# Attention in two halves of 512 tokens, each with its own diagonals, in an adaLN block on one core

## The diff under test

The attention runs in two halves of 512 tokens. Each half has a diagonal of its own of 32 KB a partition, with k first and v after it, and its own regions for the staged k, q and v, and for the softmax (40 KB each, where one had 72 KB). Of k and q, each half sends 8 transfers of 128 KB, where the kernel before had 4 of 256 KB; of v, 4 of 256 KB a half, where it had 4 of 512 KB in all. The q diagonal is 16 KB, shared by the halves, and is cleared at the start. The number of score and context products is as before. x is loaded in 16 transfers in place of 8, with the tokens in another order, and read again in two transfers. The three weights have regions of their own. The remaining modulation rows come in four transfers of 1 MB, the last two through one buffer that DVE must have read first. PE's new order is: modulation, h of half 0, k 0 with the transposes of wq in it, q 0, h of half 1, v 0, two products of k 1, modulation and gate rows, two products of k 1, scores 0, q 1, v 1, scores 1, contexts 0, the LoRA weights' products, context transposes 0, contexts 1, and then the feed-forward blocks, with context transposes 1 after the first of them.

The core of the diff (in most parts below only the new lines and those that stay are shown):

```diff
+        wm_attn_r = at("wm_attn", 0, 2 * W)
+        x_r = [at("x0", 16, NH), at("x1", 32, NH)]
+        wk_nat_r = at("wk_nat", 24, W)
+        wq_nat_r = at("wq_nat", 40, W)
+        wv_nat_r = at("wv_nat", 48, W)
+        h_full = at("h_full", 56, NH)
...
+        diag = [at("diag0", 0, SLOT * H * GP), at("diag1", 32, SLOT * H * GP)]
...
+        q2_r = at("q2", 64, STACK * H * GP)
+        ctx_r = at("ctx_c", 64, NH)
+        b_t_r = at("b_t", 72, W)
+        stage_k0, stage_v0, lb_nat_r = at("k0", 80, NH), at("v0", 80, NH), at("lb_nat", 80, W)
+        stage_q0, stage_k1, la_nat_r = at("q0", 88, NH), at("k1", 88, NH), at("la_nat", 88, W)
...
+        wm_sum = at("wm_sum", 96, W)
+        wm_next = at("wm_next", 104, W)
...
+        stage_q1, stage_v1 = at("q1", 144, NH), at("v1", 152, NH)
+        xres_r = [at("xres0", 144, NH), at("xres1", 152, NH)]
+        a_cat_r = at("a_cat", 184, IC * NB * 2 * rank)
+        steps = [at("steps0", 96, (NCH + 1) * CH), at("steps1", 160, (NCH + 1) * CH)]
...
+            def load_x(j):
+                for a in range(STACK):
+                    sp.dma_start(xn[j // NBH][GP * a:GP * (a + 1), j % NBH, :], x_abg[j, a]).then_inc(x_in[j], 16)
...
+            for c, dst in ((0, wm_sum), (1, wm_next)):
+                sp.dma_start(dst, wm[:, c, 2 * hid:6 * hid]).then_inc(wm_rest_in[c], 16)
             sp.dma_start(bs_nat, lora_bs.rearrange("(c p) r -> p c r", p=P)).then_inc(lsh_in, 16)
...
+            def to_diagonal(rows, dst, done):
+                for s in range(SLOT):
+                    for a in range(STACK):
+                        sp.dma_start(dst(s, a), rows[:, s, a, :]).then_inc(done, 16)
+            def k_to_diagonal(k):
+                sp.wait_ge(diag_zero, SLOT * (k + 1))
+                sp.wait_ge(*emptied("k", (k + 1) * IC - 1))
+                to_diagonal(k_sa[k], lambda s, a: diag_s[k][row(s, a):row(s, a) + D, s, :], k_diag_in[k])
+            def q_to_diagonal(k):
+                sp.wait_ge(q2_zero, STACK)
+                sp.wait_ge(*emptied("q", (k + 1) * IC - 1))
+                to_diagonal(q_sa[k], lambda s, a: q2_a[row(s, a):row(s, a) + D, a, :], q_diag_in[k])
+            def v_to_diagonal(k):
+                sp.wait_ge(psum_written, written("scores", (k + 1) * NSH - 1))
+                sp.wait_ge(*emptied("v", (k + 1) * IC - 1))
+                for b in range(SIDE):
+                    for a in range(STACK):
+                        q = b * STACK + a
+                        sp.dma_start(diag_s[k][H * q:H * (q + 1), q, :],
+                                     v_q[k][:, a * SIDE + b, :]).then_inc(v_diag_in[k], 16)
+            k_to_diagonal(0)
...
             for n in range(NG):
                 for c in range(IC):
                     sp.dma_start(gate_col[rank * n:rank * (n + 1), c * NB:(c + 1) * NB],
                                  gate[:, NG * c + n].partition_broadcast(rank),
                                  allow_slow_non_contiguous=True).then_inc(gate_in, 16)
+            for c in (2, 3):
+                sp.wait_ge(wm_used, c - 1)
+                sp.dma_start(wm_next, wm[:, c, 2 * hid:6 * hid]).then_inc(wm_rest_in[c], 16)
+                if c == 2:
+                    q_to_diagonal(0)
+            sp.dma_start(bias_bc[:], bias.partition_broadcast(P)).then_inc(bias_in, 16)
+            sp.wait_ge(psum_written, written("v", IC - 1))
+            sp.dma_start(chunked(kern_nat), kern.rearrange("(c p) n -> p c n", p=P)).then_inc(kern_in, 16)
             sp.wait_ge(ga_ready, 1)
             sp.dma_start(as_nat[0:rank, :], lora_as[:, :]).then_inc(lsh_in, 16)
+            k_to_diagonal(1)
+            v_to_diagonal(0)
+            q_to_diagonal(1)
+            sp.wait_ge(v_diag_in[0], 16 * QUAD)
             for c in range(IC):
                 sp.dma_start(lb_nat[:, c, :].rearrange("p (n r) -> p n r", r=rank),
                              lora_b[:, c * P:(c + 1) * P, :].rearrange("n p r -> p n r")).then_inc(lb_in, 16)
+            sp.wait_ge(k_diag_in[1], 16 * SLOT * STACK)
             sp.dma_start(la_nat, lora_a.rearrange("(c n) r i -> (n r) c i", n=NG)).then_inc(la_in, 16)
+            sp.wait_ge(q_diag_in[1], 16 * SLOT * STACK)
+            sp.dma_start(xr[0], x_rows[:, 0:NBH, :]).then_inc(x_again[0], 16)
+            v_to_diagonal(1)
+            sp.wait_ge(v_diag_in[1], 16 * QUAD)
+            sp.dma_start(xr[1], x_rows[:, NBH:NB, :]).then_inc(x_again[1], 16)
...
+            for a in range(STACK):
+                nc.gpsimd.memset(q2_a[:, a, :], 0.0).then_inc(q2_zero, 1)
...
+            take_lo(0)
             pool.wait_ge(psum_written, written("wk_t", IC - 1))
-            clear(2)
-            clear(3)
-            take_lo(range(IC, IC + 2))
+            clear(0)
+            take_lo(1)
             pool.wait_ge(psum_written, written("h_t", 2 * IC - 1))
-            clear(0)
-            pool.wait_ge(h_split, IC + 2)
-            pool.wait_ge(h_split_end, 2)
+            pool.wait_ge(h_split, 2 * IC)
             clear(1)
...
+            shift_rows(NCH)
+            shift_rows(NCH + 1)
+            normalise_rows(NCH)
+            shift_rows(NCH + 2)
+            normalise_rows(NCH + 1)
+            shift_rows(NCH + 3)
+            normalise_rows(NCH + 2)
+            gate_ctx(0, 2)
+            normalise_rows(NCH + 3)
+            gate_ctx(2, 2)
+            gate_ctx(4, 2)
+            gate_ctx(6, 2)
...
+            act.wait_ge(k_diag_in[0], 16 * SLOT * STACK)
+            for i in range(IC):
+                project_v(i)
+            act.wait_ge(q_diag_in[0], 16 * SLOT * STACK)
             for i in range(IC, 2 * IC):
                 project("k", i, k_n, 0)
...
+            def add_modulation(c):
+                dve.wait_ge(wm_rest_in[c], 16)
+                nc.vector.scalar_tensor_tensor(out=wm_sum, in0=wm_next, scalar=silu[:, 2 * IC + c:2 * IC + c + 1],
+                                               in1=wm_sum, op0=ALU.mult, op1=ALU.add).then_inc(wm_used, 1)
+                dve.wait_ge(wm_used, c)
+            dve.wait_ge(wm_rest_in[0], 16)
+            link(nc.vector.tensor_scalar(wm_sum, wm_sum, silu[:, 2 * IC:2 * IC + 1], None, ALU.mult))
+            add_modulation(1)
             for i in range(IC):
+                take_lo("wv_t", i, wv_hi, wv_lo)
+            add_modulation(2)
+            add_modulation(3)
...
+            take("mod_attn", 0)
+            pe.wait_ge(silu_ready, 1)
+            for c in range(IC):
+                mod_parts(c)
             pe.wait_ge(ident_made, 1)
+            pe.wait_ge(xn_ready, NBH - len(XN_ACT))
+            pe.wait_ge(xn_by_act, len(XN_ACT))
             h_t(0)
             pe.wait_ge(wk_in, 16 * IC)
             weight_t("wk_t", wk_nat, range(IC))
             for c in range(IC):
+                if c == 2:
+                    pe.wait_ge(wq_in, 16 * IC)
+                    weight_t("wq_t", wq_nat, range(IC))
                 pe.wait_ge(h_split, c + 1)
                 pe.wait_ge(*emptied("wk_t", c))
                 for o in range(IC):
+                    ins = project_part(take("k", o) if c == 0 else bank("k", o), 0, o, c, wk_hi, wk_lo)
                     if c == IC - 1:
                         ins.then_inc(psum_written, 1)
             pe.wait_ge(*emptied("wq_t", IC - 1))
             for i in range(2):
                 project("q", i, wq_hi, wq_lo)
+            pe.wait_ge(wv_in, 16)
+            weight_t("wv_t", wv_nat, range(IC))
+            for i in range(2, IC):
+                project("q", i, wq_hi, wq_lo)
+            pe.wait_ge(xn_ready, XN_DVE)
+            h_t(1)
+            pe.wait_ge(*emptied("wv_t", IC - 1))
+            for i in range(IC):
+                project("v", i, wv_hi, wv_lo)
+            pe.wait_ge(h_split, 2 * IC)
+            for i in range(IC, IC + 2):
+                project("k", i, wk_hi, wk_lo)
+            pe.wait_ge(ones_made, 1)
+            pe.wait_ge(wm_used, IC - 1)
+            dst = take("mod_ffn", 0)
+            for n in range(2 * IC):
+                ins = nc.tensor.matmul(dst[:, n:n + 1], wm_sum[:, hid + n * P:hid + (n + 1) * P], ones[:, 0:1],
+                                       start=True, stop=True)
+            ins.then_inc(psum_written, 1)
             gate_rows("gate_attn", 0)
             gate_rows("gate_ffn", 3 * hid)
+            for i in range(IC + 2, 2 * IC):
+                project("k", i, wk_hi, wk_lo)
+            def scores(k):
+                pe.wait_ge(k_diag_in[k], 16 * SLOT * STACK)
+                pe.wait_ge(q_diag_in[k], 16 * SLOT * STACK)
+                for s in range(NSH):
+                    dst = take("scores", k * NSH + s)
+                    for n in range(GB):
+                        for side in range(SIDE):
+                            g = side * NG2 + s * GB + n
+                            r = slice(side * STACK * H, (side + 1) * STACK * H)
+                            ins = nc.tensor.matmul(dst[r, n * P:(n + 1) * P].rearrange("p (e c) -> p e c", c=IC),
```

(167 more changed lines are left out.)

509 lines of the change are left out of this document (211 added, 298 removed).

## What the kernel has to compute

```python
# x: [1, 1024, 512], H = 32 heads, D = 16; all float32
mod = (silu(c) @ wmod).reshape(6, 512)          # sa, ca, ga, sb, cb, gb
ga, gb = sign(ga) * max(|ga|, 0.25), sign(gb) * max(|gb|, 0.25)
h = layernorm(x) * (1 + ca) + sa
q, k, v = (h @ w.T + b for w, b in ((wq, bq), (wk, bk), (wv, bv)))   # each [1024, 32, 16]
scores = einsum('shd,std->sht', q, k) / sqrt(16)                     # per token, heads x heads
context = einsum('sht,std->shd', softmax(scores), v).reshape(1024, 512)
x = x + ga * context
h = layernorm(x) * (1 + cb) + sb
# the 1024 tokens in 8 blocks of 128; each block has a mix of 16 LoRAs and one shared LoRA
out = x + gb * (h @ kernel + bias + lora(h, A_eff[block], B_eff[block]) + lora(h, A_shared, B_shared))
```

## The kernel as it stood

| | before |
|---|---|
| time, median of 2 (lowest to highest) | 227.37 us (227.09 to 227.65) |
| the profiled execution's own time | 225.04 us |
| its span in the profile | 223.1 us |
| PE busy (matrix products) | 187.8 us, 84% |
| PE weight loads busy | 154.5 us, 69% |
| DVE / ACT / POOL busy | 133.0 / 97.4 / 104.6 us |
| mean granted TensorE clock | 0.946 of full speed |
| DMA: packets, bytes | 29375, 27.89 MB |

### One profiled run, no edit

The page is one execution under the profiler, slowest core; times in us unless marked ns, Lnnn a source line. Parts: engine busy times, 40 slices in busy tenths (PEclk is TensorE's granted clock), DMA queues, the critical chain, the costliest instruction groups (busy, mean ns, idle before and its releaser), DMA issues.

```text
span 223.1 us, 3157 instructions
## 1 busy us (share of the span) xinstructions
PE 187.8 (84%) x1242; PEld 154.5 (69%) x1242; DVE 133.0 (60%) x192; ACT 97.4 (44%) x166; POOL 104.6 (47%) x66
## 2 busy tenths in 40 slices
PE   0189939799999999999999665699459799999995
PEld 0187729688878888888999544599356367777774
DVE  2978985999438000000498998453839987975231
ACT  4317006934512224445765555654700475455530
POOL 1006955743800500000489998779540259745440
PEclk9996985999999999999999959999959999999999
DMA  5999996116997199992982799498000032411121
GB/s 157 402 278 290 335 424 201 1 1 83 116 118 113 44 92 84 89 77 37 155 299 81 110 121 118 77 333 187 5 0 0 12 82 60 132 47 47 55 75 62
DMA packets 29375, 27.89 MB, mean 125 GB/s; under 512 B 16144, under 2 KB 20496, under 8 KB 28720
## 3 DMA queue, kind: packets, MB, share of 16 engines
q1 hardware_dynamic: 29360, 27.69, 61.2%
HBM read 17.20 MB, written 2.10 MB: 86 GB/s over the span
## 4 chain that ended last, share of the span: by engine, by line
PE 63%; DVE 13%; DMA 12%; POOL 4%; SPq 3%; ACT 2%; issue 2%; ACTq 0%; DVEq 0%
PE ps L925 13%; PE ps L927 12%; PE ps L926 12%; PE ps L997 9%; DMA diag<-v 8%; PE ps L915 6%; DMA wk_nat<-in_L_attn_wk_dram 4%; PE ps L1082 4%; DVE xres L855 3%; PE ps L1038 2%; POOL ctx_c L493 2%; DVE mv L705 2%; POOL kern_nat L487 2%; DVE stats L700 2%; PE ps L1062 2%
## 5 line engine op out<-in xcount | busy, mean ns | idle before, releaser
L814 DVE TENSOR_REDUCE rmax<-steps 128x32 f32<-128x1024 f32 x8 | 9.5, 1184 | 36.3 <-ACT steps L517 36.3
L456 POOL TENSOR_TENSOR steps<-steps,rmax 128x1024 f32<-128x1024 f32 x8 | 15.6, 1948 | 33.0 <-DVE rmax L814 33.0
L925 PE MATMUL ps<-hT_lo,wA_hi 128*128 128x512 f32 x64 | 26.4, 412 | 1.9 <-issue 1.5
L926 PE MATMUL ps<-hT_hi,wA_lo 128*128 128x512 f32 x64 | 25.5, 399 | 0.0
L927 PE MATMUL ps<-hT_hi,wA_hi 128*128 128x512 f32 x64 | 25.4, 397 | 0.0
L997 PEld LDWEIGHTS ps<-diag,q 128*64 128x64 f32 x256 | 19.1, 254 | 0.4 <-issue 0.4
L997 PE MATMUL ps<-diag,q 128*64 128x128 f32 x256 | 19.3, 313 | 0.0
L915 PE MATMUL ps<-ident,x 128*128 128x128 f32 x32 | 7.3, 422 | 14.1 <-ACT x L550 10.4
L508 POOL TENSOR_TENSOR b_lo<-b_cat,b_hi 64x512 fp32r<-64x512 f32 x8 | 10.5, 1308 | 16.8 <-ACT b_hi L630 16.8
L423 POOL TENSOR_TENSOR hT_lo<-h_full,hT_hi 128x512 fp32r<-128x512 f32 x6 | 7.8, 1295 | 22.4 <-DVE hT_hi L756 22.4
L915 PEld LDWEIGHTS ps<-ident,x 128*128 128x128 f32 x32 | 6.5, 226 | 14.5 <-issue 10.4
(11 more groups left out here) (122 smaller groups left out, 454.0 us busy)
## 6 DMA issues: line engine op xcount, KB each, us to landing
wm_rest<-in_L_wmod_dram SPq DMA_DIRECT2D x1, 4096.0 KB, 16.0
x<-_attn_hidden_states_dram SPq DMA_DIRECT2D x8, 256.0 KB, 6.7
wm_attn<-in_L_wmod_dram SPq DMA_DIRECT2D x4, 512.0 KB, 6.2
diag<-k SPq DMA_DIRECT2D x8, 256.0 KB, 11.6
q<-q SPq DMA_DIRECT2D x8, 256.0 KB, 11.3
diag<-v SPq DMA_DIRECT2D x4, 512.0 KB, 12.1
xres<-_attn_hidden_states_dram SPq DMA_DIRECT2D x1, 2048.0 KB, 10.0
out_dram<-xres SPq DMA_DIRECT2D x7, 256.0 KB, 2.0
```

The lines of the kernel that those rows point to most:

```text
L456: nc.gpsimd.tensor_tensor(s_rows[:, c], s_rows[:, c], rmax[:, c % 2 * RCH:(c % 2 + 1) * RCH].unsqueeze(2).to_broadcast([P, RCH, H]), ALU.s ...
L925: nc.tensor.matmul(dst, a_hi, b_lo, start=start, stop=False)
L926: nc.tensor.matmul(dst, a_lo, b_hi, start=False, stop=False)
```

## Timing with the edit

New time over old: 1.154, so slower.

The changed kernel takes 262.41 us (median of 11 runs, 257.80 to 263.65) against 227.32 us (10 runs, 223.58 to 229.36) for the kernel before: a ratio of 1.154, 95% interval 1.143 to 1.165. By the medians it is slower by 35.1 us, where 14 us less were forecast.

The account below looks back on a forecast made before the run. The prediction took TensorE to bound the kernel, but not throughout. From 227.4 us it took 25 (scores to feed-forward) and 7 (projections), added 2 (x issues) and 16 (SyncE's queue): 213 us, range 203 to 221.

Parts of the forecast that it names:

- "+2 us" for the x loads: At the kernel's start: eight more issues for x delay the start by an estimated 2 us.
- The queue's "+16 us": SyncE's queue: gate and diagonal issues delay the modulation rows to near 80 us, PE wants them near 65: +16 us.
- "-7 us" in the projections: Projections: PE has q 0 to do while it would wait for h of half 1: -7 us.
- "-25 us" from the scores to the feed-forward: First score to first low-rank product: v's transfer, half the context addition and some 4 us of overlap go: -25 us.
- the 17.18 us of the transfer of v: Chain of waits before the feed-forward: v's transfer to the diagonal, nearly all of its 17.18 us to be removed.
- the 7.56 us: Chain of waits before the feed-forward: adding all tokens' contexts to x takes 7.56 us, half to be removed.
- The prediction's rival: Late queue also delays k 1 and scores 0, half 1's softmax ends exposed: about 228 us; no separate chance given.

## Looking back

### Why the prediction was wrong

The prediction said 213 us, with 203 to 221 us as its range; the kernel takes 262.4 us. The sum was 227.4 - 25 - 7 + 2 + 16. In the traces it went so:

| stretch | forecast | measured |
|---|---|---|
| start to the first k product | +2 us | +32.5 us (52.1 against 19.6 us) |
| first k product to first score product, without q 1 and v 1 | -7 + 16 = +9 us | +12.3 us (74.5 against 62.2 us) |
| from there to the third feed-forward block | -25 us | -10.9 us |

The sum of the measured column, 33.9 us, is the difference of the spans (257.0 - 223.1).

**The main cause, the "+2 us" for the x loads: wrong by a factor of over ten.** The prediction counted eight more issues for x and nothing else. The change takes each 64 rows of x as two runs of 32 rows, and such transfers kept 0.12 of the 16 DMA engines busy (1.9 engines) at 33 GB/s in the first 12.8 us. x of half 0 was complete near 31 us, where the statistics over it ended by 7.5 us before. SyncE spent 11.55 us on the first eight issues, so the modulation weights behind them came late too, and TensorE's first work was at 32.4 us. With x in whole blocks of 128 rows again the changed kernel took 235.2 us in place of 259.7 us, 24.5 us less. The new x loads alone, put into the kernel before, took it from 225.5 to 262.1 us. Small transfers are not the reason: the same rows in twice as many transfers, each of 32 consecutive rows, took 238.1 us.

The Trainium skill states this rule in "DMA: Bandwidth & Descriptors", section "Why a DMA increments its semaphore by 16 and not by 1": a transfer runs on the largest number of engines, at most 16, that divides the slowest dimension of both its access patterns. Here these are 64 partitions and the 2 runs, so two engines by that rule; the trace agrees with 1.9. The same page of the Trainium skill asks in "Rules for kernel authors" for a dimension outermost whose size is a multiple of 16. The transfers of 32 rows have one, and with x alone in the queue their share was 0.50: more than two engines, though no run here shows that all 16 took part, since their issues came slowly (16 in 7.44 us).

**A term that was missing: the attention's modulation on TensorE.** The diff moved it from four steps on VectorE to 32 products, which the prediction did not price. The trace has 64 instructions in 13.8 us ahead of h. While x was late this was nearly free: with the modulation back on VectorE the changed kernel took 260.8 us, an interval that overlaps its own. With x early and the gate issues moved ahead it is worth 4.2 us (221.1 against 216.9 us).

**The queue's "+16 us": right in mechanism and near in size.** The prediction had the 16 gate issues standing between k of half 0 and the third part of the modulation rows, and TensorE waiting for their sum. It waited 12.5 us. With the gate issues moved ahead of k, and x in whole blocks, the time fell from 235.2 to 221.1 us, 14.1 us: the wait, and the slow work after it (the 16 products behind the wait took 3.55 us with it and 1.68 us without). The composition was off. From the k issues to the third part the queue took 16.6 us, not 28 us, because the gate issues took 11.3 us in place of the 20.87 us of the kernel before, and the eight k issues 5.2 us in place of 11.38 us.

**"-7 us" in the projections, for having q 0 to do while h of half 1 is made: it came.** With x in whole blocks and the gate issues first, these rows compare (first the kernel before, then that one; first k product to first score product):

```profile
19.55:103.80 84.25, 78.67 (x360) 64.54 (x358) 42.35 (x49) 32.25 (x40) 30.53 (x12) 0.95 0.81 126
29.30:84.00 54.70, 52.87 (x265) 43.54 (x262) 31.32 (x42) 24.68 (x33) 25.96 (x16) 1.00 0.56 116
```

Without q 1 and v 1 (22.0 us) the first is 62.2 us, so 7.5 us were won, half in time without work (5.6 to 1.8 us) and half in faster work. With the modulation on VectorE as well the stretch is 58.3 us, and 3.9 us are won.

**"-25 us" from the scores to the feed-forward: the wait for v went, but 10.9 us came of it.** From the first score to the third block's low-rank product went 189.9 - 103.8 = 86.1 us before. In the changed kernel it is 223.8 - 126.6 = 97.2 us, less 22.0 us for q 1 and v 1, so 75.2 us. The step that failed is taking the 17.18 us of the transfer of v in the chain of waits for time to be saved. In the kernel before, TensorE was busy for 10.4 of the 19.2 us from 123.4 to 142.6 us, with the LoRA weights' products, and waited for v itself for 2.1 us at the end:

```profile
123.40:142.60 19.20, 10.39 (x44) 7.91 (x44) 16.94 (x19) 10.76 (x18) 18.09 (x11) 0.82 0.89 110
sum 86.10, PE 70.46 PEld 59.58 DVE 61.73 ACT 43.96 POOL 57.42; mean PE 17.62 PEld 14.90 DVE 15.43 ACT 10.99 POOL 14.36
```

Those products have to be done in any order. So of the 17.18 us only the 8.8 us without work could go, and what the products lost to the clock of 0.82. Over the whole 86.1 us TensorE had 15.6 us without work. In the changed kernel the same stretch looks so:

```profile
134.00:156.00 22.00, 21.97 (x96) 17.86 (x96) 12.63 (x14) 10.59 (x14) 17.63 (x9) 1.00 0.99 117
...
168.00:182.00 14.00, 7.17 (x78) 5.91 (x75) 11.33 (x17) 7.84 (x14) 11.48 (x8) 0.76 0.71 166
182.00:214.00 32.00, 30.70 (x237) 23.51 (x235) 20.80 (x35) 15.48 (x33) 15.22 (x11) 1.00 0.25 50
214.00:223.80 9.80, 6.77 (x39) 4.97 (x39) 7.61 (x14) 2.79 (x8) 4.20 (x4) 1.00 0.30 82
sum 97.20, PE 85.41 PEld 70.96 DVE 61.77 ACT 50.66 POOL 58.24; mean PE 14.24 PEld 11.83 DVE 10.29 ACT 8.44 POOL 9.71
```

TensorE is busy for 85.4 of 97.2 us; 11.8 us without work are left, only 3.8 us fewer than before. The other 7.1 us of the gain are shorter work: 70.5 us before, 85.4 - 22.0 = 63.4 us now. Most of that is in two groups: the score products took 14.9 us, where they took 19.3 us, and the 32 large LoRA products (weights A) 7.1 us, where they took 9.4 us. Why the score products were shorter is not shown: the granted clock read 1.00 around both. The new gaps are two. From 168 to 182 us PE waits for banks that the contexts of half 0 hold, while VectorE, ScalarE and POOL are in the softmax of half 1 (6.8 us in all, the clock at 0.76 in that window). And the addition of the contexts of half 1 to x, half of the 7.56 us that the prediction counted as won, stands at 214.27 us in the chain, 4.00 us long, with 3.0 us of TensorE waiting behind it. This account is read from the trace; no kernel with another order here was run.

The prediction's rival had the late queue delay the scores and the softmax of half 1 exposed, for about 228 us. The delay is there, as the 12.5 us, but it is not what made the time 262.4 us.

The idea of the change was not the fault. With x in whole blocks, the gate issues first and the modulation on VectorE, the two halves took 217.2 us against 225.6 us, ratio 0.963 (0.956 to 0.970). That kernel leaves out the order of tokens that the halves need. Loads of 32 rows keep the order and cost 2.8 us more than whole blocks in the changed kernel, so an estimate for a complete kernel is 220 us; it was not run.

### What to carry to other kernels

When a diff rearranges the source or the target of a transfer, look at the outermost extent of both patterns before counting bytes and issues; with a 2 there the share was that of two engines, and everything behind it in the same queue was late. In a profile, a DMA share that stays near a small multiple of 1/16 while an engine waits for a load was the sign here. And price every term of a diff at the place where it lands: a transfer in the chain of waits counts only for the time in which the engine has nothing else to do, and an addition that is halved is only won if the second half falls beside other work.

### What the runs showed of the hardware that was not expected

- Issues of such transfers hold up the issuing queue: four issues of 256 KB took 1.91 us, eight of 128 KB in two runs took 11.55 us, and the second eight 19.61 us. The four issues of the modulation weights behind them took 6.54 us, and 1.85 us when x came in whole blocks.
- The modulation products on TensorE (128 x 128 weights, one column) took 13.78 us for 64 instructions, 215 ns each, in the changed kernel; 16 of this form took 2.04 us, 128 ns each, in the kernel before, and 3.54 us, 221 ns each, in the changed kernel with x in whole blocks, the gate issues first and the modulation on VectorE. The granted clock of the rows was 1.00 around all three, so it does not show what made two of them slow.
- A wait of 12.5 us cost 14.1 us, and the work right after it was slow: in the 17 us around it the granted clock was 0.68, and the 16 products behind it took 3.55 us in place of 1.68 us.
- Moving the 16 gate issues to a time when the queue was otherwise idle made them longer (18.05 us in place of 11.29 us), and the q issues shorter (5.08 us in place of 9.98 us). 167 GB/s flowed during the longer ones and 42 GB/s during the shorter; that this is the reason was not tested.
